# The first image is requested and measured ahead of the wk and wq work

**Trace summary.** One profiled execution on the slowest core, in us unless ns is written; L12 is line 12 of the kernel. 1 busy time (PEld: TensorE's weight loads), 2 busy tenths in 40 slices (PEclk: granted clock), 3 DMA queues, 4 the chain that ended last, 5 costly groups with the idle time before them and its releaser, 6 DMA issues.

```text
span 319.2 us, 3315 instructions; the slowest of 8 cores (314.2 to 319.2 us)
## 1 busy us (share of the span) xinstructions
PE 309.1 (97%) x1395; PEld 252.7 (79%) x1395; DVE 154.3 (48%) x250; ACT 85.4 (27%) x115; POOL 2.9 (1%) x10
## 2 busy tenths in 40 slices
PE   7977999999999999999999999999999999999995
PEld 5755888888888888888888888888888888888884
DVE  3686999855545543641691163345555442111021
ACT  3354913314333431200310141223433341100000
POOL 0001000000000000000100000000000000000000
PEclk9999899999999999999999999999999999999999
DMA  7987914074000000003022410000000000011311
GB/s 154 312 275 191 176 46 131 2 212 184 2 0 0 2 0 0 0 3 131 0 81 119 143 54 2 0 0 2 0 0 0 2 0 0 2 66 66 133 66 66
DMA packets 8222, 20.92 MB, mean 66 GB/s; under 512 B 912, under 2 KB 1168, under 8 KB 8208
## 3 DMA queue, kind: packets, MB, share of 16 engines
q1 hardware_dynamic: 8208, 20.72, 21.1%
HBM read 16.52 MB, written 4.19 MB: 65 GB/s over the span
## 4 chain that ended last, share of the span: by engine, by line
PE 90%; DMA 5%; SPq 2%; DVE 1%; ACT 0%; issue 0%; DVEq 0%
PE acc L310 69%; PE acc L324 14%; PE side L419 4%; DMA x_in<-x 3%; PE acc L335 2%; DMA r_part<-wv 2%; SPq L189 1%; DVE late L637 1%; PE setup_acc L335 1%; SPq L192 1%; ACT at_hi L528 0%; PE side L427 0%; DVEq L80 0%; DVE at_lo L594 0%; DVE mean_var L640 0%
## 5 line engine op out<-in xcount | busy, mean ns | idle before, releaser
L310 PE MATMUL acc<-yz_hi,xn_hi 128*128 128x512 f32 x128 | 41.6, 406 | 0.0
L310 PE MATMUL acc<-at_hi,yz_hi 128*128 128x512 f32 x128 | 40.9, 390 | 0.0
L310 PE MATMUL acc<-at_hi,yz_lo 128*128 128x512 f32 x128 | 40.7, 389 | 0.0
L310 PE MATMUL acc<-at_lo,yz_hi 128*128 128x512 f32 x128 | 40.7, 389 | 0.0
L310 PE MATMUL acc<-yz_lo,xn_hi 128*128 128x512 f32 x128 | 39.8, 392 | 0.0
L310 PE MATMUL acc<-yz_hi,xn_lo 128*128 128x512 f32 x128 | 39.6, 391 | 0.0
L560 ACT ACTIVATE at_hi<-side 128x512 fp32r<-128x512 f32 x32 | 19.2, 599 | 57.8 <-PE side L419 57.8
L784 DVE SCALAR_TENSOR_TENSOR x_res<-acc,g_col,x_res 128x1024 f32<-128x1024 f32 (+2 forms) x10 | 10.6, 1070 | 46.5 <-PE acc L310 46.5
L767 DVE CUSTOM_DVE_ANT_0 work<-acc,work 128x1024 f32<-128x1024 f32 x16 | 19.6, 1225 | 26.5 <-PE acc L310 26.5
L761 DVE TENSOR_TENSOR at_lo<-side,at_hi 128x512 fp32r<-128x512 f32 x32 | 22.1, 690 | 19.8 <-ACT at_hi L560 19.5
L310 PEld LDWEIGHTS acc<-yz_hi,xn_lo 128*128 128x128 f32 x128 | 24.0, 188 | 5.4
(11 more groups left out here) (97 smaller groups left out, 367.0 us busy)
## 6 DMA issues: line engine op xcount, KB each, us to landing
x_in<-x SPq DMA_DIRECT2D x8, 512.0 KB, 9.3
x_res<-x SPq DMA_DIRECT2D x8, 512.0 KB, 4.0
out<-x_res SPq DMA_DIRECT2D x7, 512.0 KB, 2.7
work<-wk SPq DMA_DIRECT2D x4, 256.0 KB, 6.9
work<-wq SPq DMA_DIRECT2D x4, 256.0 KB, 7.8
x_res<-wp_t SPq DMA_DIRECT2D x4, 256.0 KB, 11.5
work<-wq_t SPq DMA_DIRECT2D x1, 1024.0 KB, 7.9
work<-wk_t SPq DMA_DIRECT2D x1, 1024.0 KB, 10.6
```

Of the source, the lines that this page charges most:

```text
L310: last = pe.matmul(acc[slot][:, h * H:(h + 1) * H], l, r[:, h * H:(h + 1) * H], start=(k == 0 and n < len(streams)), stop=(k == K - 1 and ...
```

**Starting point.**

| what | value |
|---|---|
| median of 3 runs | 319.84 us (319.5 to 320.38) |
| span of the profiled execution | 319.2 us |
| spans of the 8 cores | 314.2 to 319.2 us |
| PE busy | 309.1 us (97%) |
| DVE busy | 154.3 us (48%) |
| ACT busy | 85.4 us (27%) |
| chain that ended last, PE | 90% |
| chain that ended last, DMA | 5% |

**Computes.**

```
xg   = x.reshape(b, 8, c // 8, n)                  # b=16, c=512, n=32*32=1024
xn   = (xg - mean) * rsqrt(var + eps)              # group norm, then gamma, beta
q, k, v = wq@xn + bq, wk@xn + bk, wv@xn + bv       # 512 x 512 weights
attn = softmax(q^T k * c**-0.5)                    # 1024 x 1024 per image
out  = x + (wp @ (v attn^T) + bp)
```

**Change tried.** The four transfers of image 0 (512 KB each) are issued before the eight chunks of wk and wq (256 KB each) instead of between them, and VectorE runs the four `channel_stats` before the eight low parts of wk and wq. TensorE's and ScalarE's programs are unchanged.

```diff
@@ block.sync
+            for c in range(CT):
+                load_x(0, c)
             for k in range(CT):
                 load_chunk(wk_in, k, wk, wk_loaded)
                 load_chunk(wq_in, k, wq, wq_loaded)
                 if k == 0:
                     sp.dma_start(vec[:, :, :], vectors.rearrange("p (n c) -> p n c", n=3)).then_inc(vec_loaded, 16)
-                else:
-                    load_x(0, k - 1)
-            load_x(0, CT - 1)
             for k in range(CT):
                 if k == 2:
                     load_chunk(wp_in, 3, wp_t, wp_loaded)
@@ block.vector
+            for c in range(CT):
+                channel_stats(0, c)
             for k in range(CT):
                 qk_lo(k)
-                if k > 0:
-                    channel_stats(0, k - 1)
-            channel_stats(0, CT - 1)
```

**Estimate beforehand.** TensorE was taken to bound the kernel from the image's first product on. A 14.2 us start, 22 us of matmuls, 2.5 us slow start and 0.3 us group sums gave 39.0 us; 319.84 + 1.2 = 321.0 us, range 318.3 to 323.2.

**After the run.** The kernel now needs 0.92% more time.

The changed kernel takes 322.89 us (median of 4 runs, 322.6 to 323.19) against 319.92 us for the kernel before (319.5 to 320.38, measured in turn with it). The ratio is 1.0092, with a 95% interval of 1.0075 to 1.0108: 2.97 us slower. Some executions on all eight cores are several per cent longer, at a lower clock on one die, whatever the kernel; all times and ratios here leave these out. The profiled execution has a span of 320.9 us on core 0; the eight cores lie between 318.6 and 320.9 us.

A forecast was written before the change was run, and what follows sets the result against it.

The forecast's parts named there:

- the time follows the moment at which the image's first product begins: Whole kernel: TensorE works almost without a gap from the image's first products, at 37.64 us before, to the end.
- the sum: Setup up to the image's first product: 14.2 us start, 22 us matmuls, about 2.5 us half speed, 0.3 us group sums: 39.0 us.
- The start of TensorE: First weights matmul: wk and wq follow 2.1 MB of image, first pair through at about 12.5 us, TensorE starts near 14.2 us.
- The matmuls at 0.23 us: TensorE's setup before the image's first product: 96 matmuls starting 0.23 us apart at full speed, 22 us in all.
- The slow start: TensorE's first weights matmuls after the idle time: a start at half speed adds about 2.5 us.
- The start moves from 37.64 to 39.0 us, 1.3 us later: Image's first product: begins 1.3 us later than before, taking the kernel from 319.84 us, plus 1.2, to 321.0 us.
- The statistics' own lead buys nothing: VectorE's earlier statistics: no gain, because the group sum is still placed behind all wk/wq matmuls.

**Why the prediction was right in its direction and too small in its size.**

The main cause of the measured 2.97 us: the 2.1 MB of the image go ahead of the first weights, so TensorE gets its first weights matmul at 13.1 to 14.4 us instead of 5.0 to 6.0 us, and it does the first 7 to 13 of them at half speed (0.43 us from start to start instead of 0.23), with no later wait that would hide this. What the change takes away in return, the wait for the last wv chunk and the low clock behind it, is worth less. With only half of the image ahead of the weights, TensorE started at 9.2 to 10.7 us and the kernel took 320.06 us, as long as before (ratio 0.9994, 0.9956 to 1.0032). With the idle time filled by 44 warm-up matmuls instead of 7, and nothing else changed, it took 320.43 us and the ratio to the kernel before fell from 1.0092 to 1.0035; so about 1.8 us of the loss (0.8 to 2.8 us by the ends of the two intervals) are the half-speed start, and the rest is the lateness, less what the change took away.

Point by point:

- That the time follows the moment at which the image's first product begins was right. From there to VectorE's last output both kernels take 278.27 us. Behind that output core 0 of the changed kernel, the slowest, took 3.9 us to the end of its span where all cores of the kernel before took 3.3; the sum had no term for these 0.6 us, and their cause is open.
- The start of TensorE, forecast at 14.2 us from the bytes moved in the kernel before (2.09 MB by 11.0 us) and the lag of ScalarE behind them, was 13.61 us on the slowest core. The matmuls at 0.23 us (22 us in all) held. The slow start, put at 2.5 us, cost (20.10 - 13.61) - 16 x 0.23 = 2.8 us there, over its first 16 matmuls, and 1.4 us on the core that lost least. The sum, 39.0 us for the first product, came out at 38.74 us, in part by luck: a start forecast 0.6 us too late and a half-speed stretch forecast 0.3 us too short partly cancel. The Trainium skill, "TensorE: Matmul & The Clock Gate", section "Wait — 56ns, not 53.3ns?", gives 426.7 ns from start to start for 512 columns at the 1.2 GHz level; the trace's 0.43 us agrees. It gives 215.7 ns at 2.4 GHz; here the spacing was 0.228 us, so the measurement stands.
- The step that failed is the term it was subtracted from: "The start moves from 37.64 to 39.0 us, 1.3 us later" (the difference is 1.4 us, and the sum then adds 1.2). 37.64 us was the slowest core of one profiled execution with a span of 319.2 us, and the difference was added to 319.84 us, the median of timed executions. The two do not belong together. In every execution of these kernels that is used here and has both on record, the time is 1.7 to 1.9 us above the slowest core's span, so an execution with a span of 319.2 us takes about 321.0 us, more than any that was timed for the comparison (319.5 to 320.38 us). The median of 319.92 us belongs to a slowest span of 318.1 us. Less the 281.6 us that the kernel before takes from the first product to the end of the span (319.2 - 37.64), this begins the image at 36.5 us, and 39.0 - 36.5 gives a loss of 2.5 us; with the 0.6 us at the end it is 3.1 us, against 2.97 measured. In 25 later executions of the kernel before, the slowest core's span was 316.9 to 321.5 us, the middle one 318.2; in the changed kernel's four it was 320.8 to 321.4.
- The core at 37.64 us was so late because TensorE waited for the last wv chunk and then fell to a granted clock of 0.50. Core 6 of the same execution resumed at 29.18 us after the same wait, stayed at 1.00 and had the first product at 36.14 us; core 1 resumed at 29.11 us, so 1.5 us of its lateness are the clock. The other seven cores had the first product at 32.7 to 37.2 us; the mean of all eight was 35.4 us. After the change all eight had it at 37.1 to 38.9, with a mean of 38.4: the change makes the cores nearly equal and all of them late.
- "The statistics' own lead buys nothing" was half wrong. It buys nothing at the group sum, but it lets SyncE request the last two wv chunks earlier: the third at 13.05 instead of 21.34 us and the last at 21.49 instead of 22.34 us, while TensorE comes to them later. With the transfers of the change and VectorE's old order the kernel took 326.23 us (ratio 1.0189): the fourth statistic ended at 26.1 us, the last wv chunk was requested at 27.1 us and landed 5.6 us later. The sum held this gain without naming who earned it, so it had the right total for the wrong owner.
- The two halves cannot be added. The transfers of the change alone cost 1.9%, VectorE's new order alone 2.8% (329.09 us, TensorE waiting 14.8 us for low parts behind the fourth statistic), and both together 0.9%, because each half takes away the wait that the other makes.

What stays open: how the 1.2 us left after the warm-ups divide between late weights and the warm-ups that overran them (the first weights matmul came at 14.1 us in the mean of the cores, against 13.8 us with 7 warm-ups); no kernel separated these. Open is also what lengthened the end of some cores by up to 0.6 us.

**What to carry to other kernels.**

Order the first transfers by what the bounding engine can start on, and count a start at half speed as well as the lateness, where no later wait hides it. When a wait is removed by a reorder, find the wait that the reorder makes; here the gap behind the statistics was worth less than the empty start that replaced it, and moving half of the image showed no cost (ratio 0.9956 to 1.0032). On several cores, compare all cores with all cores: the slowest core of one profile can be an outlier of the very wait that the change removes. Before a difference from a profile is added to a median of times, check that the profiled execution is one that the median stands for.

**What the runs showed of the hardware.**

TensorE's restart after idle time went both ways within small differences. With 36 warm-ups, six cores had been idle for 0.7 to 2.2 us and ran at full speed; the core idle for 2.7 us fell to half speed within its first four matmuls (1.28 us for them, then 0.43 us apart), and the one idle for 3.1 us was at half speed from the first. In the kernel before, core 1 fell to the lower level a little over 1 us after a wait of 1.8 us (granted clock 0.68, then 0.50), while core 6, after waits of 2.1 us in two pieces, stayed at 1.00. After the same 7 warm-ups and 0 to 1.2 us of idle time, two cores of the kernel before ran their first weights matmuls at full speed and six ran some 3 to 10 of them at half speed.

The column of the granted clock does not always show a half-speed start. In the changed kernel core 0 ran its matmuls 0.43 us apart from 13.6 to 18.9 us under a column of 1.00; core 1 had the same spacing under 0.50, as these windows of the two cores show (core 0 first; us, busy times of PE, PEld, DVE, ACT and POOL, PEclk, DMA share, GB/s):

```profile
13.60:18.90 5.30, 5.29 (x13) 4.12 (x13) 3.20 (x5) 2.85 (x5) 0.00 (x0) 1.00 1.00 319
```

```profile
15.00:17.00 2.00, 2.00 (x6) 1.53 (x5) 1.02 (x2) 1.04 (x3) 0.00 (x0) 0.50 1.10 309
```

The distance between the starts of matmuls tells the speed where the column does not.
